# Layer norm variances as rows in column tiles, spread to the partitions through DRAM, in a listed order

## The edit

The chunks of a norm now form units: (0, 1), (2, 3, 4), (5, 6) for norm F, and (0, 1), (2, 3, 4), (5), (6) for norm A. In a unit of more than one chunk the variance product of each chunk has 32 columns of weights in place of 128 (`avgrow`, of which two columns are not zero), so that each lands in its own 32 partitions of one bank, with one row for each image. One Ln and one Exp then serve the whole unit. SyncE stores the rows of each chunk to DRAM (one small DMA each), waits for them, and loads them back with two DMAs that repeat every row in the 48 partitions of its image, into the buffer in which the squares were. VectorE's multiplication waits for these loads. A unit of one chunk works as before, without DRAM. The squares' buffer holds five chunks (three before), shared with the deviations, so the squares of chunks 5 and 6 wait for the normalised chunks 0 and 1; the centred products use a ring of five banks (four before), the variances one (two before). The first and third stretches follow listed orders: `P1` and `P3` for TensorE and ScalarE, `P1_DVE` and `P3_DVE` for VectorE ("c" centre and square, "v" variance and deviation of a unit, "n" multiply, "x" gate tile, "t" mixer_out, "z" idft2). In the first stretch chunks 5 and 6 come behind gate tile 4, and VectorE multiplies them in the second stretch, ahead of the second chunk of the feed-forward layer. SyncE does the spreads of norm F ahead of a round's output stores, and those of norm A behind them. The loops of ScalarE and VectorE are changed as the TensorE loop shown here.

```diff
-LAG = 2
+LN_G = {"F": [(0, 1), (2, 3, 4), (5, 6)], "A": [(0, 1), (2, 3, 4), (5,), (6,)]}
+UNIT_OF = {ln: {n: g for g, chunks in enumerate(units) for n in chunks} for ln, units in LN_G.items()}
+SPREADS = {ln: [sum(len(chunks) > 1 for chunks in units[e::2]) for e in range(2)] for ln, units in LN_G.items()}
+SV = 5
 T_LAST = {n: min(2 * n + 1, NX - 1) for n in range(NT)}
 T_AFTER = {m: [n for n in range(NT) if T_LAST[n] + 3 == m] for m in range(NX)}
 T_LATE = [n for n in range(NT) if T_LAST[n] + 3 >= NX]
-BESIDE_LN = [[("t", n) for n in T_LATE[:1]], [("t", n) for n in T_LATE[1:]]] + [[("z", n)] for n in range(NZ)] + [[]]
+P1 = [("c", 0), ("c", 1), ("x", 1), ("v", 0), ("c", 2), ("x", 2), ("c", 3), ("c", 4), ("x", 3), ("v", 1), ("x", 4),
+      ("t", 0), ("c", 5), ("x", 5), ("c", 6), ("x", 6), ("t", 1), ("v", 2)]
+P1_DVE = [("x", 1), ("x", 2), ("x", 3), ("n", 0), ("n", 1), ("x", 4), ("x", 5), ("n", 2), ("n", 3), ("n", 4),
+          ("x", 6)]
+P3 = [[("t", 5), ("c", 0), ("c", 1)], [("t", 6), ("c", 2), ("v", 0), ("c", 3)], [("z", 0), ("c", 4), ("v", 1)],
+      [("z", 1)], [("z", 2)], [("z", 3), ("c", 5)], [("z", 4), ("c", 6), ("v", 2)], [("z", 5), ("v", 3)]]
+P3_DVE = [("z", 0), ("z", 1), ("z", 2), ("n", 0), ("n", 1), ("z", 3), ("z", 4), ("n", 2), ("n", 3), ("n", 4), ("z", 5),
+          ("n", 5), ("n", 6)]
...
+    rs_dram = nc.dram_tensor("rstd_bounce", [2, 3, 2, CH], f32, kind="Internal").ap()
...
-            sq = sb("squares", [128, LAG + 1, CH], at=part)
-            ve = sb("var_rstd", [128, 2, CH], at=part)
+            sv = sb("squares_rstd", [128, SV, CH], at=part)
+            rs = sb("rstd_rows", [96, 2, CH], at=part)
...
-                for n in range(NCH + LAG):
-                    if n < NCH:
-                        side.append(("xc" + ln, n, ln_s[ln], n, stream, n % 4))
-                    if n >= LAG:
-                        side.append(("var" + ln, n - LAG, ve_s[ln], n - LAG, stream, 4 + n % 2))
+                for g, chunks in enumerate(LN_G[ln]):
+                    for n in chunks:
+                        side.append(("xc" + ln, n, ln_s[ln], n, stream, n % 5))
+                    side.append(("var" + ln, g, ve_s[ln], g, stream, 5))
+
+            def last_norm(ln, i):
+
+                if ln == "F":
+                    return ("A", i + 1) if i + 1 < PAIRS else ("F", i - 1)
+                return ("F", i - 2) if i > 1 else ("A", i - 1 if i else None)
+
+            def spread_done(ln, i, g):
+
+                lots = {"A": (i, max(i - 1, 0)), "F": (min(i + 2, PAIRS), i)}[ln]
+                return 32 * (lots[0] * SPREADS["A"][g % 2] + lots[1] * SPREADS["F"][g % 2] + g // 2 + 1)
...
+                stored = [0]
+
+                def spread(ln, i):
+                    for g, chunks in enumerate(LN_G[ln]):
+                        if len(chunks) > 1:
+                            sp.wait_ge(rs_s[ln].sem, rs_s[ln].done(i, g))
+                            for at in range(len(chunks)):
+                                sp.dma_start(rs_dram[g % 2, at], rs[32 * at:32 * at + 2, g % 2, :]).then_inc(row_s, 16)
+                                stored[0] += 16
+                            sp.wait_ge(row_s, stored[0])
+                            first = chunks[0] % SV
+                            for b in range(2):
+                                sp.dma_start(sv[64 * b:64 * b + C, first:first + len(chunks), :],
+                                             rs_dram[g % 2, 0:len(chunks), b, :].unsqueeze(0)
+                                             .to_broadcast([C, len(chunks), CH])).then_inc(bc_s[g % 2], 16)
+
                 def body(f, m, t):
                     if f is not None:
                         for k in range(XR):
                             load(f, k)
+                    if t is not None:
+                        spread("F", t)
                     for k in range(NCH):
                         if t is not None:
                             store(t, k)
                         if f is not None and k + XR < NCH:
                             load(f, k + XR)
+                    if f is not None:
+                        spread("A", f)
...
-                    nc.scalar.activation(sq[:, n % (LAG + 1), :], bank_of["xc" + ln, n][:, 0:CH], ACT.Square)\
-                        .then_inc(sq_s[ln].sem, 1)
-
-                def rstd(ln, i, n):
-
-                    act.wait_ge(vr_ps[ln].sem, vr_ps[ln].done(i, n))
-                    if n >= 2:
-                        act.wait_ge(ln_s[ln].sem, ln_s[ln].done(i, n - 2))
-                    nc.scalar.activation(ve[:, n % 2, :], bank_of["var" + ln, n][:, 0:CH], ACT.Ln, bias=c("lneps"))\
+                    if n >= SV:
+                        act.wait_ge(ln_s[ln].sem, ln_s[ln].done(i, n - SV))
+                    else:
+                        other, rnd = last_norm(ln, i)
+                        if rnd is not None:
+                            act.wait_ge(ln_s[other].sem, ln_s[other].done(rnd))
+                    nc.scalar.activation(sv[:, n % SV, :], bank_of["xc" + ln, n][:, 0:CH], ACT.Square,
+                                         bias=c("padone")).then_inc(sq_s[ln].sem, 1)
+
+                def rstd(ln, i, g):
+
+                    chunks = LN_G[ln][g]
+                    rows = slice(0, 32 * len(chunks)) if len(chunks) > 1 else slice(0, 128)
+                    buf = rs[rows, g % 2, :] if len(chunks) > 1 else sv[:, chunks[0] % SV, :]
+                    act.wait_ge(vr_ps[ln].sem, vr_ps[ln].done(i, g))
+                    if g >= 2 and len(chunks) > 1:
+                        act.wait_ge(bc_s[g % 2], spread_done(ln, i, g - 2))
+                    nc.scalar.activation(buf, bank_of["var" + ln, g][rows, 0:CH], ACT.Ln, bias=c("lneps", rows))\
                         .then_inc(ve_s[ln].sem, 1)
-                    act.wait_ge(ve_s[ln].sem, ve_s[ln].done(i, n))
-                    nc.scalar.activation(ve[:, n % 2, :], ve[:, n % 2, :], ACT.Exp, scale=-0.5)\
-                        .then_inc(rs_s[ln].sem, 1)
+                    act.wait_ge(ve_s[ln].sem, ve_s[ln].done(i, g))
+                    nc.scalar.activation(buf, buf, ACT.Exp, scale=-0.5).then_inc(rs_s[ln].sem, 1)
...
-                    pe.wait_ge(sq_s[ln].sem, sq_s[ln].done(i, n))
+                    pe.wait_ge(sq_s[ln].sem, sq_s[ln].done(i, LN_G[ln][n][-1]))
                     free("var" + ln, n)
-                    mm(bank_of["var" + ln, n][:, 0:CH], c("avg"), sq[:, n % (LAG + 1), :]).then_inc(vr_ps[ln].sem, 1)
+                    for at, k in enumerate(LN_G[ln][n]):
+                        ins = mm(bank_of["var" + ln, n][32 * at:32 * at + 32, 0:CH], c("avgrow"), sv[:, k % SV, :]) \
+                            if len(LN_G[ln][n]) > 1 else \
+                            mm(bank_of["var" + ln, n][:, 0:CH], c("avg"), sv[:, k % SV, :])
+                    ins.then_inc(vr_ps[ln].sem, 1)
...
-                    for n in range(NCH + LAG):
-                        if t is not None and n < NCH:
+                    for kind, n in P1:
+                        if t is not None and kind == "c":
                             centre("F", t, n, None, xb)
-                        if m is not None and n + 1 < X1:
-                            dft2(m, n + 1)
-                        if t is not None and n >= LAG:
-                            variance("F", t, n - LAG)
-                        if m is not None:
-                            for k in T_AFTER[n + 1] if n + 1 < X1 else ():
-                                mixer_out(m, k)
+                        if m is not None and kind == "x":
+                            dft2(m, n)
+                        if t is not None and kind == "v":
+                            variance("F", t, n)
+                        if m is not None and kind == "t":
+                            mixer_out(m, n)
...
-                    dve.wait_ge(rs_s[which].sem, rs_s[which].done(i, n))
-                    src, r = bank_of["xc" + which, n][:, 0:CH], ve[:, n % 2, :]
+                    g = UNIT_OF[which][n]
+                    if len(LN_G[which][g]) > 1:
+                        dve.wait_ge(bc_s[g % 2], spread_done(which, i, g))
+                    else:
+                        dve.wait_ge(rs_s[which].sem, rs_s[which].done(i, g))
+                    src, r = bank_of["xc" + which, n][:, 0:CH], sv[:, n % SV, :]
...
+                        if t is not None and n == 1:
+                            layernorm("F", t, 5)
+                            layernorm("F", t, 6)
...
+        put("avgrow", rows, b, np.full((C, 1), 1.0 / C))
```

More of the change, by code:

```diff
@@ L72 @@
 P_COLS = dict(wa1=192, wa2=C, fw1=128 * HB, fw2=128 * HB, a1g=MH, a1b=MH, a1m=MH, a1v=MH, a2g=C, a2v=C)
-C_COLS = dict(cen=128, avg=128, pair=128, ident=128, ones=32, qmask=2, kmask=2, f1=2 * NQ, i1=2 * NJ,
+C_COLS = dict(cen=128, avg=128, avgrow=32, pair=128, ident=128, ones=32, qmask=2, kmask=2, f1=2 * NQ, i1=2 * NJ,
               padone=1, lneps=1)
@@ L263, in build @@
```

(66 more changed lines are left out.)

## The program it belongs to

```python
def _ln_t(v, eps=1e-05):
    m = jnp.mean(v, axis=-1, keepdims=True)
    s = jnp.var(v, axis=-1, keepdims=True)
    return (v - m) / jnp.sqrt(s + eps)
...
x = _L0_conv_ref(x, ...)              # (32, 48, 56, 56): attention, then the MLP
t = _to_tokens(x)                     # (32, 3136, 48)
t = t + _L1_attn_ref(_ln_t(t), ...)   # matmul 48->96, FFT over the tokens, gates, inverse FFT, 96->48
t = t + _L1_ffn_ref(_ln_t(t), ...)    # 48 -> 192 -> 48 with e5m2 operands
```

## Baseline

| | |
|---|---|
| Time, median of 3 runs | 3071.22 us (3069.41 to 3079.95) |
| Time of the profiled execution | 3082.14 us |
| Its span | 3080.2 us |
| TensorE matmul (PE) busy | 2695.5 us, 88% |
| TensorE weight load (PEld) busy | 1872.1 us, 61% |
| ScalarE (ACT) busy | 2004.8 us, 65% |
| VectorE (DVE) busy | 1940.2 us, 63% |
| GpSimd (POOL) busy | 487.5 us, 16% |
| Chain that ended last | PE 39%, ACT 16%, DVE 6%, issue 4% |

### Profiler output for the unedited kernel

How to read it: one execution, slowest core, us unless ns; L and a number is a source line. 1 busy time by engine, 2 the same in 40 slices (tenths; PEclk the granted TensorE clock), 3 DMA queues, 4 the chain that set the end, 5 groups by cost and what they waited for, 6 DMA issues and landing times.

```text
span 3080.2 us, 133553 instructions
## 1 busy us (share of the span) xinstructions
PE 2695.5 (88%) x56874; PEld 1872.1 (61%) x56874; DVE 1940.2 (63%) x3440; ACT 2004.8 (65%) x4241; POOL 487.5 (16%) x624
## 2 busy tenths in 40 slices
PE   0089999999999788999999999999999999999986
PEld 0077777777777545665755756646657557466463
DVE  4578888888888724546556456465465564654655
ACT  0077777777777646657667577576576675775764
POOL 4022222222222200011011010010110110100102
PEclk9999999999999999999999999999999999999998
DMA  9822222222222110011010010010110100100001
GB/s 160 155 63 65 64 64 64 65 64 64 64 65 64 44 28 17 9 27 32 3 33 19 16 33 13 23 33 6 30 30 6 34 17 18 33 13 23 22 7 29
DMA packets 146423, 124.80 MB, mean 41 GB/s; under 512 B 106064, under 2 KB 139856, under 8 KB 144336
## 3 DMA queue, kind: packets, MB, share of 16 engines
q1 hardware_dynamic: 137648, 97.95, 14.8%
q0 software_dynamic: 8192, 19.28, 1.9%
q10 hardware_dynamic: 288, 3.24, 0.3%
HBM read 81.86 MB, written 38.54 MB: 39 GB/s over the span
## 4 chain that ended last, share of the span: by engine, by line
PE 39%; ACT 16%; DVE 6%; issue 4%; DVEq 0%; ACTq 0%; POOLq 0%; POOL 0%
PE bank L1003 39%; ACT var_rstd L876 3%; ACT gate_t L895 2%; ACT gate_u L899 2%; ACT gate_t L897 2%; ACT squares L868 2%; ACT gate_u L906 1%; ACT ffn_y L924 1%; DVE ffn_y L1267 1%; ACT mixer_out L916 1%; DVE ffn_hidden L1270 1%; DVE gate_t L1228 1%; ACT mixer_in L975 1%; ACT var_rstd L879 1%; DVE gate_u L1231 1%
## 5 line engine op out<-in xcount | busy, mean ns | idle before, releaser
L843 POOL TENSOR_TENSOR out_chunk<-tokens_tail,ffn_o 128x448 f32<-128x448 f32 x112 | 117.8, 1052 | 1766.8 <-DVE ffn_o L1275 1766.8
L653 DVE TENSOR_REDUCE max<-bank 113x16 f32<-113x784 f32 x256 | 248.3, 970 | 65.1 <-PE bank L567 65.1
L656 DVE TENSOR_TENSOR shifted<-bank,max 113x784 f32<-113x784 f32 x256 | 250.0, 976 | 32.8 <-DVE max L653 0.2
L1003 PE MATMUL bank<-xmid_chunk,weights 64*128 64x448 f32 (+1 forms) x672 | 230.8, 602 | 43.0 <-ACT ffn_o L929 17.3
L1003 PEld LDWEIGHTS bank<-forward_twiddles,dft 128*96 128x96 f32 x1600 | 198.9, 168 | 107.0 <-issue 58.1
L489 ACT ACTIVATE probsT<-bank 113x392 f32<-113x392 f32 x512 | 228.3, 506 | 54.4 <-PE bank L583 54.4
L1226 DVE SCALAR_TENSOR_TENSOR gate_u<-bank,minus_rd,gate_t 96x256 f32<-96x256 f32 (+1 forms) x208 | 97.6, 469 | 253.5 <-ACT gate_u L899 248.0
L1003 PE MATMUL bank<-forward_twiddles,dft 128*96 128x128 f32 x1600 | 220.9, 282 | 22.6 <-DVE gate_t L1228 13.6
L567 PE MATMUL bank<-k,q 64*49 64x98 f32 x8192 | 202.6, 247 | 27.1 <-issue 26.3
L868 ACT ACTIVATE squares<-bank 128x448 f32<-128x448 f32 x224 | 121.4, 542 | 158.6 <-PE bank L1003 158.6
L567 PEld LDWEIGHTS bank<-k,q 64*49 64x49 f32 x8192 | 180.0, 121 | 68.3 <-issue 68.3
(11 more groups left out here) (127 smaller groups left out, 5821.4 us busy)
## 6 DMA issues: line engine op xcount, KB each, us to landing
x_stats_in<-x_dram SPq DMA_DIRECT2D x32, 588.0 KB, 25.4
x_group<-x_dram SPq DMA_DIRECT2D x256, 73.5 KB, 2.6
x_residual<-x_dram SPq DMA_DIRECT2D x256, 73.5 KB, 1.9
x_mid<-x_mid_group POOLq DMA_DIRECT2D x256, 73.5 KB, 2.1
xmid_chunk<-x_mid SPq DMA_DIRECT2D x224, 84.0 KB, 2.1
out_dram<-out_chunk SPq DMA_DIRECT2D x224, 84.0 KB, 1.9
forward_twiddles<-twiddles_dram ACTq DMA_DIRECT2D x1, 1600.0 KB, 6.7
inverse_twiddles<-twiddles_dram ACTq DMA_DIRECT2D x1, 1568.0 KB, 10.7
```

Source lines behind the costliest of these rows:

```text
L653: nc.vector.tensor_reduce(top, src, AX.X, ALU.max).then_inc(mxs.sem, 1)
L656: nc.vector.tensor_tensor(p[PROW, b, :, :, :, 0:WT].rearrange("p r w s t -> p r (w s) t"), src, top.unsqueeze(3).to_broadcast([64 + WT, 2, ...
L843: nc.gpsimd.tensor_tensor(ob[:, k % 2, :], xb[:, tok], o16[:, k % 2, :], ALU.add)\
L1003: return nc.tensor.matmul(dst, lhs, rhs, start=start, stop=stop)
```

## Measured

The kernel now needs 1.4% more time.

| | before | changed |
|---|---|---|
| Time, median | 3075.59 us (4 runs) | 3123.03 us (4 runs, 3113.6 to 3129.41) |
| Ratio, 95% interval | | 1.0137 [1.0105, 1.0169] |
| Time and span of the profiled execution | 3082.14, 3080.2 us | span 3111.9 us |
| PE busy | 2695.5 us | 2636.7 us |
| ACT busy | 2004.8 us | 1910.1 us |

The kernel became 47 us slower, though TensorE is busy for 59 us less and ScalarE for 95 us less. The work went away as meant; waits came in its place. The windows of one round of the changed kernel answer to the earlier trace rows: first stretch, the wait after it, the start of the second stretch, and the third. The columns are the length, then busy time and instructions of PE, PEld, DVE, ACT and POOL, then the granted clock of TensorE, DMA share and GB/s.

The account below looks back on a forecast made before the run. ScalarE and TensorE were taken to bound the first stretch, TensorE the third. 16 rounds times about 2.7 us save 43 us, the ends give back about 12: 31 us saved, 3040 us, range 2985 to 3095 us.

Parts of the forecast that it names:

- The failed step: First stretch: four products (3.7 us) and four deviations (4 to 5 us) go; VectorE's wait leaves about 2.5 us of 4.
- Column tiles were priced as one product for a unit: Variance products on TensorE: column tiles run side by side, so a unit costs one product, 0.92 us.
- some 2.5 us a round would remain for norm F: First stretch: about 2.5 us of the 4 us saved remain after VectorE's wait holds back dft2.
- The wait that was to take 1.5 us: VectorE waits for chunks 2 to 4 ahead of gate tile 6, leaving about 2.5 of 4 us.
- nearly nothing of its 2.8 us would be left: Third stretch: three products (2.8 us) go, but idft2's last copy and two chunks stand behind chunks 2 to 4 on VectorE.
- The way through DRAM: Stores and loads of a unit's rows: 6 to 7 us from Exp to multiplication.
- The way named as strongest for a slower kernel: Spread of 9 us or more stalls VectorE in both stretches; rounds lose 1.5 us, about 3105 us; slower overall 0.28.
- 12 us were forecast: Rounds at both ends have too little other work to cover the spreads and give back about 12 us.

## Looking back

### Why the prediction was wrong

The change was forecast to save 31 us, to 3040 us (2985 to 3095), and it cost 47 us, to 3123 us.

**The main cause: banks of PSUM, not foreseen.** The change holds the centred products of norm F's chunks 5 and 6 in two banks until VectorE multiplies them in the second stretch, behind gate tile 7, and the ring of banks gives the same two to the first MLP products. TensorE, whose list is in order, stood there for 3.55 to 4.32 us in each of fourteen rounds. With other banks for the first six tiles of that stretch (the rest go round banks 0 to 5) and nothing else altered, the kernel took 3071.1 us, 52 us less, and was even with the one before (ratio 0.9995 [0.9975, 1.0014]). The stretches agree: the first lost 2.3 us a round to the wait (27.18 us with it, 24.85 without), and the second 1.3 us (43.43 and 42.09), and fourteen times 3.7 is 51 us. The failed step: the prediction put the end of the first stretch by the engines' work and by the order on VectorE, and never followed who reads a bank last and who wants it next.

**The clock made the wait dearer.** The 1.3 us of the second stretch are the clock: the mean granted clock was 0.75 in the 6.7 us behind the wait in one round and 0.56 in another, and 1.00 at the same place in a round with the banks mended. The first MLP products then took 3.65 us for 1.97. In the changed kernel the second stretch took 41.6 us in the one round of thirteen in which the clock stayed at 1.00, 43.2 us in the seven with a short stay at 0.50, and 43.9 to 44.6 us in the five with one twice as long. With the banks mended two rounds of thirteen had such a stay, at 43.2 us where the others took 41.9. The two levels are those that the Trainium skill gives (TensorE: Matmul & The Clock Gate, What's actually happening: 1.2 GHz after idling, 2.4 GHz when busy), and the trace agrees: every stay below 1.00 was at 0.50 and began in a wait of TensorE or shortly behind one. A wait does not always bring one: the wait of 3.55 us did not. The kernel before the change had short stays too, in six rounds of thirteen. The prediction had no term for the clock.

**Work taken from the first stretch: right in size, in part by luck.** Column tiles were priced as one product for a unit, and three of them took 0.95 us where one product took 0.92. The forecast that some 2.5 us a round would remain for norm F holds once the bank wait is gone: first and second stretch together took 66.9 us then, and 69.35 before, so 2.4 us. But it did not come as forecast. The wait that was to take 1.5 us, VectorE's for chunks 2 to 4 ahead of gate tile 6, was hardly there: in ten rounds of thirteen the loads had landed when VectorE came, and in the others it waited 0.04 to 0.37 us. The first stretch became no shorter all the same (24.73 us before, 24.85 with the banks mended, of which 1.71 us is a wait for ScalarE to read `ffn_y`), and the gain is in the second, 44.62 us before and 42.09 then. With norm F put back alone the second stretch was 44.3 us again, and the changed kernel gained only 22 us (3100.9 us), since the saving went with the wait. With the banks mended and norm A put back to its old form, the kernel took 3051.9 us and was 0.65% faster than before (ratio 0.9935 [0.9907, 0.9963]).

**Norm A: the sign missed.** The forecast was that nearly nothing of its 2.8 us would be left. In fact the third and fourth stretch became 1.0 us longer (0.7 and 0.3). Putting norm A alone back to its old form made the changed kernel 19 us faster (3103.6 us), and where the banks were mended the ratio went from 0.9995 to 0.9935 with it. The work removed was worth less than priced: with no stores and no loads at all, the third stretch took 20.56 us against 22.22 before the change, so 1.7 us and not 2.8. And the latency took more than that: with it the third stretch is 22.94 us and the fourth 0.3 us longer by the clock, 2.7 us together. VectorE comes to chunks 2 to 4 before their deviations have landed (in one round it waited 1.87 us), with idft2's last copy and the last two chunks behind them, and TensorE then idles, 2.05 us in that round.

**The way through DRAM: estimated rightly, at 6 to 7 us.** From the end of the Exp to the landing it took 6.6 us for three chunks in the first stretch and 6.9 in the third (medians of 13 rounds), and 5.0 us for two chunks; one round of norm A had 7.7 us up to the multiplication, which is on the high side. The larger unit has one more store and half as many bytes again to load: its loads landed in 4.2 us, those of two chunks in 3.0. The ten loads of 84 KB issued right behind norm A's do not show in the median, as norm F's three chunks, without them, also took 4.2 us. The Trainium skill (DMA: Bandwidth & Descriptors, Anatomy of one DMA — SWDGE (gpsimd) path) gives a fixed cost of about 2.0 us to a DMA that GpSimd issues. These DMAs come from SyncE, and the trace has times of the same size for them: 1.9 and 2.1 us for the stores and loads of 84 KB before the change, and 1.8 us from the Exp to the issue of the loads, in which the stores landed.

All of the latency together is dear: without stores and loads the changed kernel took 3056.1 us, 67 us less, which is more than the banks gave. But the forecast had counted as much (1.5 us of norm F and nearly 2.8 of norm A in each of 16 rounds, and 12 us at the ends, some 80 us), and the bank wait not at all. The way named as strongest for a slower kernel, a spread of 9 us or more, was not what happened: with no spread at all TensorE still waited 3.43 us at the same place. Both mended together, the banks and the latency, was not run.

**The ends: about right.** 12 us were forecast; the start and the last norm F became 4.6 and 4.9 us longer.

**A small cost, unseen.** The squares got a bias column, and went from 543 to 633 ns. The Trainium skill (ScalarE: Activation LUTs, What ACT_TABLE_LOAD costs) gives about 93 ns for each such operand, and the trace agrees. With norm F in its old form and this bias the first stretch was 0.64 us longer, which seven such squares would explain; in the new order, taking the bias out gave no difference that the runs can tell.

### What to carry to other kernels

When a read of PSUM is moved later, follow its bank: find the next tile in that bank, and ask whether an engine that works in order stands there with its whole list. Work removed from a bound engine turns into idle time at the first such point, and a wait of some us of TensorE can be paid a second time in its clock. A small result that goes through DRAM costs two DMAs in a row, 5 to 8 us here, so it belongs where the next 8 us of the reading engine's list do not need it.

### What the runs showed of the hardware

Three column tiles of 32 with their own squares took 0.95 us together, against 0.92 us for one product on all 128 columns. The clock of TensorE fell to half for some us at or behind thirteen of fourteen waits of 3.6 to 4.3 us (mean 0.75 and 0.56 over 6.7 us in two of them), and returned to 1.00 with work. DMAs of 168 and 252 KB that repeat rows of DRAM in 48 partitions, issued in pairs, landed in 3.0 and 4.2 us. A bias column costs an activation of 448 elements 90 ns.
